# Operand forms on VectorE, block order on every engine, and pair-wide adds on GpSimd in a four-layer graph network

### What does this kernel compute?

```python
# layer 0, hypergraph convolution, twice, with a LayerNorm between
H = (adj != 0); w = adj[:, 0, :]
Dn = where(H @ w > 0, 1 / (H @ w), 0); Be = where(H.sum(1) > 0, 1 / H.sum(1), 0)
conv = lambda x, W, b: Dn * (H @ (Be * (H.T @ (x @ W.T)))) + b
y0 = conv(layer_norm(relu(conv(h, W1, b1))), W2, b2) + h
# layer 1, graph attention
e = leaky_relu(Wh @ a1 + (Wh @ a2).T); att = softmax(where(adj > 0.5, e, -9e15), axis=1)
y1 = elu(att @ Wh)
# layer 2, diffusion
alpha = adj * exp(leaky_relu(sj + si + ab)); T = alpha / (alpha.sum(-1) + 1e-12)
y2 = relu(h @ Wk[0] + (T @ h) @ Wk[1] + (T @ T @ h) @ Wk[2] + biases)
# layer 3, attention by row sums
w = softmax(sum(q @ k.T / 8 * adj, -1)); y3 = w * (h @ Wv.T)
```

### What was edited?

VectorE's operations take other forms. Centring drops its ReLU, which moves to the copy and the residue behind the transpose, and writes a sum to a tile that nothing reads. A comparison, a clamp and a few small products are rewritten so that one operand comes from PSUM or is an immediate. The edge logits of layer 2 use exp(max(a, 0.2a)) = max(exp(a), exp(0.2a)), with both exponentials on ScalarE. In the ELU, exp is written back to PSUM. The scaling of the attention values moves from ScalarE to VectorE. The sums of the hidden rows (`hs`) and the last residue of `hT` move from VectorE to GpSimd. GpSimd's adds of one graph (256 columns) become adds of two (512 columns). Every engine's list of blocks is reordered, with the waits adapted.

```diff
 # VectorE
 def centred(...):
     def tail(g):
         dve.wait_ge(ag, value(g + 1))
-        dve.tensor_scalar(dst[:, g, :], src[:, g, :], mv[:, layer, g, 0:1], 0.0, ALU.subtract,
-                          ALU.max).then_inc(done, 1)
+        dve.tensor_scalar(dst[:, g, :], src[:, g, :], mv[:, layer, g, 0:1], None, ALU.subtract, ALU.add,
+                          accum_out=unread[:, layer, g:g + 1]).then_inc(done, 1)
...
+def low_of_relu(parts, where, src):
+    return dve.scalar_tensor_tensor(parts[1][where], src, 0.0, parts[0][where].bitcast(F32), ALU.max,
+                                    ALU.subtract)
...
-    dve.tensor_copy(binc_T[:, :, C:C + 1], adj_f[:, :, 0:1]).then_inc(S["x_read"], G)
+    dve.tensor_reduce(binc_T[:, :, C:C + 1], adj_f[:, :, 0:1], AX_X, ALU.max).then_inc(S["x_read"], G)
...
-        dve.tensor_scalar(binc_T[:, g, 0:C], inc_T[:, g, :], cnt[:, 0, g:g + 1], None,
-                          ALU.mult).then_inc(S["binc_ready"], 1)
+        dve.tensor_scalar(binc_T[:, g, 0:C], inc_T[:, g, :], cnt[:, 1, g:g + 1], None, ALU.mult, ALU.add,
+                          accum_out=unread[:, 0, g:g + 1]).then_inc(S["binc_ready"], 1)
...
-    dve.tensor_tensor(deg[:, 3, :], deg[:, 2, :], deg[:, 1, :], ALU.mult).then_inc(S["deg_ready"], G)
+    dve.scalar_tensor_tensor(deg[:, 2, :].rearrange("p (b g) -> p b g", b=2), degrees(), 0.0,
+                             deg[:, 1, :].rearrange("p (b g) -> p b g", b=2), ALU.is_gt,
+                             ALU.mult).then_inc(S["deg_ready"], G)
...
-    dve.scalar_tensor_tensor(el[:, s, :], el[:, s, :], 1.0, x1[:, s, :], ALU.min,
-                             ALU.add).then_inc(S["ea_ready"], 2)
+    dve.scalar_tensor_tensor(el[:, s, :], ps[:, 4 * b, :].rearrange("p (g d) -> p g d", g=2), 0.0,
+                             x1[:, s, :], ALU.max, ALU.add).then_inc(S["ea_ready"], 2)
...
-    dve.scalar_tensor_tensor(zb[:], zb[:], SLOPE, zb[:], ALU.mult, ALU.max).then_inc(S["lb_ready"], G)
+    dve.tensor_tensor(zb[:], ps[:, 4, :].rearrange("p (g c) -> p g c", g=G), zb[:],
+                      ALU.max).then_inc(S["zb_ready"], G)
...
-def front_last_low(r):
-    dve.wait_ge(S["hT_ready"], r.front(HC))
-    dve.tensor_tensor(hTs[1][:, HC - 1, :], hT[:, HC - 1, :], hTs[0][:, HC - 1, :],
-                      ALU.subtract).then_inc(S["hT_last"], G)
-def front_hs(r):
-    dve.tensor_tensor(hs[:], hT[:, 0:2, :], hT[:, 2:4, :], ALU.add).then_inc(S["hs_half"], G)
-    dve.wait_ge(S["hs_half"], r.front(G))
-    dve.tensor_tensor(hs[:, 0, :], hs[:, 0, :], hs[:, 1, :], ALU.add).then_inc(S["hs_done"], G)
...
-    dve.tensor_tensor(rz[:, 1, s], rz[:, 0, s], rs[:, 1, s], ALU.mult).then_inc(S["rz_ready"], 2)
+    for g in (2 * b, 2 * b + 1):
+        dve.tensor_scalar(wh[:, g, :], ps[:, 4 + g, 0:D], rz[:, g:g + 1], rs[:, 1, g:g + 1], ALU.mult,
+                          ALU.mult).then_inc(S["whs_ready"], 1)
 # GpSimd
+def add_h(r, k):
+    pool.wait_ge(S["hT_ready"], r.front(3 + k))
+    pool.tensor_tensor(hs[:, k, :], hT[:, k, :], hT[:, 2 + k, :], ALU.add).then_inc(S["hs_half"], G // 2)
+def join_h(r):
+    pool.wait_ge(S["hs_half"], r.front(G))
+    pool.tensor_tensor(hs[:, 0, :], hs[:, 0, :], hs[:, 1, :], ALU.add).then_inc(S["hs_done"], G)
...
 def add_bias(r, b):
-    for g in (2 * b, 2 * b + 1):
-        pool.wait_ge(S["p0_copied"], r.mid(g + 1))
-        pool.tensor_tensor(p0[:, g, :], p0[:, g, :], bk[:], ALU.add).then_inc(S["p0b_ready"], 1)
+    s = slice(2 * b, 2 * b + 2)
+    pool.wait_ge(S["p0_copied"], r.mid(2 * b + 2))
+    pool.tensor_tensor(p0[:, s, :], p0[:, s, :], bk[:].rearrange("p (a d) -> p a d", a=1)
+                       .broadcast_to((P, 2, D)), ALU.add).then_inc(S["p0b_ready"], 2)
...
 # ScalarE
-            act.activation(zb[:, g, :], ps[:, 4, g * C:(g + 1) * C], ACT.Identity,
-                           bias=sjc[:, g:g + 1]).then_inc(S["zb_ready"], 1)
...
-    act.activation(zb[:], zb[:], ACT.Exp).then_inc(S["eb_ready"], G)
+    for g in (2 * b, 2 * b + 1):
+        act.activation(zb[:, g, :], ps[:, 4, g * C:(g + 1) * C], ACT.Exp, bias=sjc[:, 1, g:g + 1],
+                       scale=SLOPE).then_inc(S["zb5_ready"], 1)
+    for g in (2 * b, 2 * b + 1):
+        act.activation(ps[:, 4, g * C:(g + 1) * C], ps[:, 4, g * C:(g + 1) * C], ACT.Exp,
+                       bias=sjc[:, 0, g:g + 1]).then_inc(S["eb_ready"], 1)
 # TensorE, the middle of its list of blocks
-    mid_p2(r)
-    mid_p1(r, 0)
-    mid_b2(r)
-    mid_p1(r, 1)
-    late_h3(r, 0)
-    front_w2(r, (2,))
-    late_h3(r, 1)
-    front_w2(r, (3,))
-    late_vqk(r, 0)
-    mid_ap(r)
-    late_vqk(r, 1)
-    front_c2(r)
-    mid_az(r)
+    mid_p1(r, 0); mid_p2(r, 0); mid_p2(r, 1); mid_p2(r, 2); mid_p2(r, 3); mid_p1(r, 1)
+    front_w2(r, 1)
+    mid_b2(r)
+    front_w2(r, 2)
+    mid_p1(r, 2); mid_p1(r, 3)
+    front_sums(r, 0); front_sums(r, 1)
+    late_h3(r, 0)
+    front_sums(r, 2)
+    late_h3(r, 1)
+    front_sums(r, 3)
+    late_vqk(r, 0)
+    front_w2(r, 3)
+    mid_ap(r, 0); mid_ap(r, 1); mid_ap(r, 2); mid_ap(r, 3)
+    front_c2(r, 0); front_c2(r, 1); front_c2(r, 2)
+    late_vqk(r, 1)
+    mid_az(r, 0)
+    front_c2(r, 3)
...
```

More of the change, by code:

```diff
@@ L343, in next_d, with next_y @@
                 for g in range(G):
-                    last = spread(ps[:, 0, g * C:(g + 1) * C], deg[:, 3, g:g + 1])
+                    last = spread(ps[:, 0, g * C:(g + 1) * C], deg[:, 2, g:g + 1])
                 last.then_inc(S["rd_spread"], G)
-            def next_y(r):
+            def next_y(r, c):
                 wait(pe, S["vb_ready"], r.mid(G))
-                wait(pe, S["q_ready"], r.front(G))
+                if c == 0:
+                    wait(pe, S["q_ready"], r.front(G))
+                else:
+                    wait(pe, S["vqk_copied"], r.late(3))
                 pe.wait_ge(S["gt_ready"], r.next(G))
[L352 to L359, removed]
+                for g in range(G):
+                    pe.wait_ge(S["h0_ready"], r.next(g + 1))
+                    last = product(ps[:, 1 + c, g * C:(g + 1) * C], lambda k: h0[:, g, c * P:(c + 1) * P],
+                                   lambda k: gt[:, g, :], 1)
+                last.then_inc(S["yT_ready"], 2)
             U_BANKS = (5, 6, 7, 1)
@@ L371, in late_h3 @@
             def late_h3(r, b):
[L373 to L378, removed]
+                wait(pe, S["p1_copied"], r.mid(2 * b + 2))
+                if not r.has_mid and b == 1:
+                    wait(pe, S["wcol_ready"], r.tail(G))
@@ new lines, in late_h3, with mid_h2, front_h1 @@
+                if b == 0:
+                    wait(pe, S["hT_ready"], r.front(G))
+                transposes(S["h3_ready"], r.late, (1, 2), S["h3T_ready"], b)
+            def mid_h2(r, b):
+                pe.wait_ge(S["x2_ready"], r.mid(2 * b + 2))
+                transposes(S["h2_ready"], r.mid, (0, 4), S["h2T_ready"], b)
+            def front_h1(r, b):
+                wait(pe, S["vqk_copied"], r.late(b + 1))
+                wait(pe, S["hT_hi"], r.front(b + 2))
+                transposes(S["h1_ready"], r.front, (6, 7), S["h1T_ready"], b)
@@ L379, in transposes @@
+            def transposes(h_ready, value, banks, ready, b):
+                for g in (2 * b, 2 * b + 1):
                     pe.wait_ge(h_ready, value(g + 1))
-                    if g % 2 == 0:
-                        for s_, v_ in free[g // 2]:
-                            wait(pe, s_, v_)
                     for c in range(KC):
-                        last = pe.transpose(ps[:, banks[g // 2], ((g % 2) * KC + c) * P:((g % 2) * KC + c + 1) * P],
+                        last = pe.transpose(ps[:, banks[b], ((g % 2) * KC + c) * P:((g % 2) * KC + c + 1) * P],
@@ L400, in mid_p1, with mid_p2 @@
-            def mid_p1(r, b):
-                wait(pe, S["wcol_ready"], r.tail(G))
-                for g in (2 * b, 2 * b + 1):
[L404 to L410, removed]
+            def mid_p2(r, g):
+                pe.wait_ge(S["h2T_copied"], r.mid(2 * (g // 2) + 2))
+                if g == 0:
+                    pe.wait_ge(S["h2T_lo"], r.mid(G))
+                else:
+                    wait(pe, S["hT_hi"], r.front(g))
+                split_product(ps[:, 4 + g, 0:D + 2], lambda a, c: h2Ts[a][:, g, c, :],
+                              lambda b, c: wl2s[b][:, c, K2:K2 + D + 2], KC,
+                              0, (S["h2T_lo"], r.mid(2 * (g // 2) + 2))).then_inc(S["p2_ready"], 1)
@@ L420, in _, with front_w2 @@
             Z_BANKS = (3, 5)
[L422 to L432, removed]
+            def front_w2(r, g):
+                b = g // 2
+                if b == 0:
+                    wait(pe, S["wex_ready"], r.tail(G))
+                else:
+                    wait(pe, S["p2_copied"], r.mid(2))
+                pe.wait_ge(S["hT_hi"], r.front(G))
+                split_product(ps[:, Z_BANKS[b], (g % 2) * D:(g % 2 + 1) * D],
+                              lambda a, c: hTs[a][:, c, g * C:(g + 1) * C], lambda b, c: w2s[b][:, c, :], HC,
```

(169 more changed lines are left out.)

509 lines of the change are left out of this document (265 added, 244 removed).

### What does the profiler show before the change?

One profiled execution on the slowest core, in us unless ns is written; L12 is line 12 of the kernel. 1 busy time (PEld: TensorE's weight loads), 2 busy tenths in 40 slices (PEclk: granted clock), 3 DMA queues, 4 the chain that ended last, 5 costly groups with the idle time before them and its releaser, 6 DMA issues.

```text
span 1645.7 us, 34999 instructions
## 1 busy us (share of the span) xinstructions
PE 1504.6 (91%) x9936; PEld 1327.4 (81%) x9936; DVE 1408.9 (86%) x3980; ACT 982.4 (60%) x2153; POOL 1054.1 (64%) x1266
## 2 busy tenths in 40 slices
PE   3889999999999999999999999999999999999974
PEld 3778888888888888888888888888888888888864
DVE  6688889888889988888988888998888898888853
ACT  3345675655666665567565566656566756556643
POOL 4565676666676666667666667666766766666633
PEclk9799999999999999999999999999999999999987
DMA  4000111100111110111110011111011101001000
GB/s 144 20 15 19 46 46 33 45 31 26 45 45 45 32 45 19 38 45 45 32 45 28 30 45 45 45 32 45 15 43 45 45 32 45 26 31 45 26 26 33
DMA packets 75362, 63.21 MB, mean 38 GB/s; under 512 B 2880, under 2 KB 70848, under 8 KB 75200
## 3 DMA queue, kind: packets, MB, share of 16 engines
q1 hardware_dynamic: 75328, 62.80, 11.7%
HBM read 37.62 MB, written 16.78 MB: 33 GB/s over the span
## 4 chain that ended last, share of the span: by engine, by line
DVE 41%; issue 20%; PE 15%; POOL 13%; ACT 9%; DVEq 1%; POOLq 0%; ACTq 0%
DVE stats L973 6%; PE ps L311 6%; POOL rs L784 6%; POOL x L846 5%; DVE h L991 5%; PE ps L315 3%; PE ps L296 3%; DVE z L1112 3%; ACT wh L624 2%; DVE x L1120 2%; ACT pT L744 2%; DVE mv L977 2%; DVE p L1080 2%; PE ps L384 2%; DVE hsq L1091 2%
## 5 line engine op out<-in xcount | busy, mean ns | idle before, releaser
L624 ACT ACTIVATE p<-ps,rs 128x256 f32<-128x256 f32 x384 | 154.4, 478 | 225.1 <-PE ps L315 196.7
L794 POOL TENSOR_TENSOR p<-p,bk 128x256 f32<-128x256 f32 x128 | 92.8, 746 | 240.2 <-ACT p L624 240.2
L832 POOL TENSOR_TENSOR hT_lo<-hT,hT_hi 128x512 fp32r<-128x512 f32 x96 | 125.6, 1313 | 132.1 <-ACT hT_hi L641 121.1
L784 POOL TENSOR_TENSOR rs<-var_e,neg_half 128x4 f32<-128x4 f32 x160 | 187.0, 1169 | 23.7
L384 PE MATMUL ps<-ident,h 128*128 128x128 f32 x768 | 137.9, 289 | 51.4 <-DVE h L991 47.7
L311 PE MATMUL ps<-wl_hi,h2T_hi 128*128 128x256 f32 (+1 forms) x768 | 174.3, 309 | 1.4 <-DVE h2T_lo L895 1.4
L384 PEld LDWEIGHTS ps<-ident,h 128*128 128x128 f32 x768 | 83.4, 142 | 98.8 <-DVE h L991 96.6
L991 DVE TENSOR_SCALAR h<-x,mv 128x256 f32<-128x256 f32 x256 | 155.6, 627 | 2.2
L315 PE MATMUL ps<-wl_hi,h2T_lo 128*128 128x256 f32 (+1 forms) x768 | 155.5, 284 | 0.0
L311 PE MATMUL ps<-wl_lo,h2T_hi 128*128 128x256 f32 (+1 forms) x768 | 155.2, 284 | 0.0
L879 POOL TENSOR_TENSOR x3n<-p,x 128x256 f32<-128x256 f32 x128 | 100.8, 818 | 71.3 <-ACT p L737 71.3
(11 more groups left out here) (168 smaller groups left out, 4537.7 us busy)
## 6 DMA issues: line engine op xcount, KB each, us to landing
x_in<-in_x SPq DMA_DIRECT2D x32, 512.0 KB, 4.4
out_x<-x SPq DMA_DIRECT2D x32, 512.0 KB, 2.8
adj_f<-in_adjT SPq DMA_DIRECT2D x32, 256.0 KB, 3.5
adj_m<-in_adjT SPq DMA_DIRECT2D x32, 256.0 KB, 2.8
adj_l<-adj_m SPq DMA_DIRECT2D x32, 256.0 KB, 2.3
hsq<-in_rows SPq DMA_DIRECT2D x1, 1152.5 KB, 9.7
vqk<-in_l_wk SPq DMA_DIRECT2D x3, 256.0 KB, 8.4
x<-in_w1T SPq DMA_DIRECT2D x1, 512.0 KB, 6.3
```

The lines of the kernel that those rows point to most:

```text
L624: return act.activation(dst, src, ACT.Copy, scale=scale)
L784: pool.tensor_tensor(rs[:, layer, :], var_e[:, layer, :], neg_half[:], ALU.pow).then_inc(done, G)
L832: pool.tensor_tensor(hTs[1][:, hc, :], hT[:, hc, :], hTs[0][:, hc, :], ALU.subtract).then_inc(S["hT_lo"], 1 if hc else 2)
```

### How long did it take before?

| what | value |
|---|---|
| median of 3 runs | 1645.03 us (1644.6 to 1646.78) |
| the profiled execution's own time | 1647.62 us |
| its span in the profile | 1645.7 us |
| TensorE (PE) busy | 1504.6 us, 91% |
| weight loads (PEld) busy | 1327.4 us, 81% |
| VectorE (DVE) busy | 1408.9 us, 86% |
| GpSimd (POOL) busy | 1054.1 us, 64% |
| ScalarE (ACT) busy | 982.4 us, 60% |
| mean granted clock of TensorE | 0.979 |

### What was expected?

The prediction took VectorE as the largest part of the chain of waits, with TensorE setting the end after the change. Two thirds of TensorE's 75 plus 30 us, 70 us, off 1645 gave 1575 us, between 1540 and 1625 us.

### What happened to the run time?

New time over old: 0.9388, so faster.

The changed kernel takes 1545.13 us (median of 4 runs, 1543.85 to 1546.49), against 1645.9 us for the kernel before, timed beside it. The ratio is 0.9388, with a 95% interval from 0.9371 to 0.9404: 100.8 us less, and faster. The profiled execution has a span of 1543.6 us.

A forecast was written before the change was run, and what follows sets the result against it.

The forecast's parts named there:

- the first step of the prediction: VectorE operations reading SBUF are held when GpSimd runs; the centring takes 627 ns on the mean, 0.35 us when free.
- The accumulating form takes about 0.35 us: Centring on VectorE: always about 0.35 us in the accumulating form, taking 71 us off VectorE over 256 centrings.
- Four scalings in each round cost VectorE at most 61 us: Scalings moved from ScalarE to VectorE, four a round: at 475 ns each, at most 61 us added.
- VectorE falls to about 1230 us: VectorE's busy time: from 1408.9 us to about 1230 us in sum, most of the fall on the path.
- product of two columns: A VectorE product, 485 ns each: it goes altogether, taking 31.0 us off VectorE.
- TensorE then sets the end: After VectorE's fall TensorE bounds the kernel; it was idle for 141 us, near 65 us of it filling and draining.
- Two thirds of 105 us come back: TensorE's waits in the steady rounds: of 105 us, visible and hidden, about two thirds, 70 us, are regained.
- 75 us of visible idle time: TensorE's idle time left in the steady rounds, without filling and draining in the first and last slices: about 75 us.
- 30 us hidden in its busy time: Gaps inside the recorded spans of TensorE's short matmuls: perhaps 30 us more to regain.
- The new order as the helper of the forms: TensorE's list: independent matmuls placed before nearly every product that waits, to bring back about 70 us.
- The sums leave VectorE: Sums of the hidden rows move from VectorE to GpSimd, taking 51.1 and 39.6 us off VectorE.
- The way to the other side: GpSimd's added work delays the masked matrix over 1 us a round: about 1680 us; chance of slower overall 0.08.

### Why was the prediction right, and where it was wrong?

The prediction was 1575 us, from 1540 to 1625 us, and faster; the kernel took 1545.13 us against 1645.9 us, in the range, 5 us above its lower end.

**The main cause.** The centring of the LayerNorms, an operation of VectorE from SBUF to SBUF, was held whenever it started beside a subtraction or an addition of two wide tensors on GpSimd, and TensorE's transposes waited for it: 122 of the 256 centrings of x took 941 ns on the mean, the others 320 to 355 ns, and TensorE stood idle for 51.4 us ahead of the transposes. The accumulating form isn't held. With only the centring put back into its plain form, the changed kernel took 1646.69 us, the time of the kernel before (ratio 1.0001, 0.9992 to 1.0011), and its mean for the centring of x went from 462 to 806 ns. With that form and two like it put alone into the kernel before, the time fell by 59.9 us, to 1586.65 us. The other 41.5 us come from the new order of blocks, the moved work and the smaller forms together, and come only with the accumulating forms in place. That the centring is held by GpSimd and that a form that isn't held gives the larger part of the gain was the first step of the prediction, and it was right. It was put too widely, as a hold on every operation that reads SBUF whenever GpSimd runs: the statistics, which read the same x, took 425 ns on the mean before and 426 ns after, and in the kernel before GpSimd's small instructions of 128x4 held no centring. Why the accumulating form escapes the hold is not shown by any run; that it does, is.

**The accumulating form takes about 0.35 us.** Missed by a little: it is recorded with 462 ns. The 0.35 us were read from a plain centring that nothing held, and the accumulating form is slower than that. The 71 us that were to come off VectorE here were 42 us (155.6 less 113.6).

**Four scalings in each round cost VectorE at most 61 us.** They took 63.4 us, 537 ns each in place of the 475 ns of the nearest row. This product by two columns is dearer than that row.

**VectorE falls to about 1230 us.** It fell to 1236.9 us, by 172.0 us, but the sum behind it doesn't come out: 71, 31.0, 51.1, 39.6 and 21.6 us (the last residue by its row of the kernel before, L1086) less 61 us are 153.3 us, which leads to 1256 us and not to 1230. That the measured time is near 1230 us is luck. Measured, the named terms are 42.0 (centring), 31.0 (product of two columns), 90.7 (sums) and 21.6 us (last residue) less 63.4 us (scalings), 121.9 us in all. Three operations that were not counted make the rest: a column copy went from 22.5 to 5.0 us, a product of four columns from 22.1 to 5.2 us, and the leaky ReLU of the attention from 43.0 to 26.5 us, together 50.9 us. That GpSimd had held them is argued from their means (703, 690 and 672 ns before, 158, 162 and 415 ns after) and was tried for none alone.

**TensorE then sets the end.** Right: from 200 to 1400 us TensorE was busy for 1174.94 of 1200 us, against 1139.07 us before, and its share of the chain of waits went from 15% to 72%.

**Two thirds of 105 us come back.** The prediction added 75 us of visible idle time of TensorE to 30 us hidden in its busy time, and took two thirds. This is the step that failed in size. The gaps hidden in TensorE's busy time were put at 30 us. TensorE's busy time fell by 46.8 us with the same 9936 matmuls, so the hidden part alone gave back more than the whole that was assumed for it. Of the visible 141 us of idle time, 55.3 us came back, near the 50 us that two thirds of 75 us make. The two together, 102.1 us, are the fall of the span.

**The new order as the helper of the forms.** The prediction took the order as the way by which TensorE gets its waits back, and that holds only together with the forms: with accumulating forms the new order and placing were worth 41.5 us (1586.65 to 1545.13 us), with three plain forms they took 1655.62 us, 9.1 us more than the old. It was not foreseen that a plain centring would be held for longer in the new order, 809 against 627 ns, nor that TensorE's clock would fall to 0.98 there.

**The sums leave VectorE.** The prediction counted them as VectorE's busy time alone, 51.1 and 39.6 us. With the sums back on VectorE the changed kernel took 1580.5 us, 35.4 us more, though VectorE had 20% of idle time: the two adds stand in front of the small products of the edges there, and TensorE waited 30.4 us for what hangs on them.

**The way to the other side.** A kernel at about 1680 us was named for the case that GpSimd's new work delays what TensorE waits for. In the changed kernel it doesn't happen, as the order puts the row sums later: in the round at 820 us GpSimd's last join ends at 820.23 us, and TensorE begins with them at 820.92 us. With the forms and the moved sums in the old order it does: 1680.96 us. There TensorE waits 1.55 us for GpSimd in a round, 53.0 us in all, and its granted clock falls from 1.00 to 0.50 soon after. The rival was real, and the new order is what kept it away; what delayed TensorE were the row sums and not the masked matrix that the prediction named. That the number agrees is chance: 1680 us was given without a sum, and nothing in it stood for the clock.

**Adds of two graphs on GpSimd.** The prediction had no term for them. With adds of one graph in their place, the kernel took 1548.5 us. The width of these pieces is worth 3.4 us at most.

### What carries over to other kernels?

Look for one instruction of VectorE whose duration jumps between two values under the same shape, and lay GpSimd's timeline beside it. If the long ones end just behind GpSimd's instruction (here 0.15 us), try a form that isn't held, even one that is slower alone: 0.46 us every time beats a mix of 0.35 and up to 1.4 us where TensorE waits for it. Before blaming a held instruction for a wait, follow the chain from the waiting one back: the inverse square root that was held for a microsecond in each round lay on no path. Test a change of several parts as a table of four, since here moving the sums to GpSimd was worth 35.4 us in one order and cost 94.3 us in the other.

### What did the hardware show that was not expected?

- GpSimd is held as well, and by little work of its own: with the sums of the hidden rows put back on VectorE, an inverse square root on four columns, 1.03 us, took 2.11 us beside an add of two SBUF tensors on VectorE that began 0.01 us later. The one that came first by the record was the one that waited, in 29 of 32 rounds. The other way round it held nothing: of the plain centrings in the kernel before, 29 started while such an inverse square root ran, and all took about 0.35 us.
- Behind a wait of 1.55 us on TensorE, with dense matmuls before and after it (the moved sums in the old order), the granted clock fell to 0.50 (1.2 in place of 2.4 GHz) in one stretch of 2 us and to 0.65 in the next. The changed kernel, with waits of at most 0.4 us in the steady rounds, stays at 1.00, and so do the kernel before, with one of 0.8 us in each round, and the one with the sums back on VectorE, with one of 1.0 us. With the plain centring in the changed kernel, which has two or three waits of 0.8 to 1.4 us in most rounds, the mean from 200 to 1400 us is 0.97.
